# A graph network kernel: one operand of the narrow one-hot compare moves from PSUM to an SBUF table

### What does this kernel compute?

```python
def _gcn_layer(h_in, W, b, src, dst, norm, deg_inv, n):
    h = h_in @ W
    msg = h[src] * norm[:, None]
    agg = jax.ops.segment_sum(msg, dst, num_segments=n)
    return agg + h * deg_inv[:, None] + b
...
h = jax.nn.relu(_gcn_layer(x, W1, b1, src, dst, norm, deg_inv, n))
h = jax.nn.relu(_gcn_layer(h, W2, b2, src, dst, norm, deg_inv, n))
h = jax.nn.relu(_gcn_layer(h, W3, b3, src, dst, norm, deg_inv, n))
```

### Which lines change?

A new SBUF buffer `number` holds each of the numbers 0 to 127 eight times, as 16-bit floats. It is written once, before the first set, and the stage waits for it. The narrow one-hot compares with this buffer instead of the PSUM bank. The wide one-hot and the one-hot of the gathered rows still read PSUM.

```diff
@@ buffers of sum_edges, if build
+            number, number_made = buf("number", [P, P, HOT_SET], F16), sem("number_made")
@@ mark_lists
                     nc.vector.tensor_tensor(hot_lo[:, i % HOT_SETS, :, :],
                                             m.digits[:, 0, at].unsqueeze(1).to_broadcast([P, P, HOT_SET]),
-                                            scale_ps(P).unsqueeze(2).to_broadcast([P, P, HOT_SET]), ALU.is_equal)
+                                            number[:], ALU.is_equal)
                     nc.vector.tensor_tensor(hot_hi[:, i % HOT_SETS, :, :],
                                             m.digits[:, 1, at].unsqueeze(2).to_broadcast([P, HOT_SET, W]),
                                             scale_ps(W).unsqueeze(1).to_broadcast([P, HOT_SET, W]),
@@ in_groups
                 nc.vector.tensor_copy(scale_ps(W), m.iota_h[:]).then_inc(scale_made, 1)
                 dve.wait_ge(scale_made, 1)
                 if build:
+                    nc.vector.tensor_copy(number[:], m.iota_h[:, 0:P].unsqueeze(2).to_broadcast([P, P, HOT_SET]))\
+                        .then_inc(number_made, 1)
+                    dve.wait_ge(number_made, 1)
                     sets = built_tiles * groups_of // HOT_SET
```

### What did one profiled run look like?

The page is one execution under the profiler, slowest core; times in us unless marked ns, Lnnn a source line. Parts: engine busy times, 40 slices in busy tenths (PEclk is TensorE's granted clock), DMA queues, the critical chain, the costliest instruction groups (busy, mean ns, idle before and its releaser), DMA issues. The chain is left out here.

```text
span 2915.7 us, 43448 instructions
## 1 busy us (share of the span) xinstructions
PE 2346.3 (80%) x14233; PEld 1649.0 (57%) x14233; DVE 1566.4 (54%) x3005; ACT 1019.7 (35%) x2492; POOL 1368.3 (47%) x1583
## 2 busy tenths in 40 slices
PE   3926999999869999999699985999683507999940
PEld 3814666667645555544355532999653406999940
DVE  4887999999771111102211064555587844667742
ACT  3334555555520000001100013545384514555520
POOL 0056777777417777750376640000237562344444
PEclk9997999999989999999899987999895557999975
DMA  6046888888646767640599931000031112323228
GB/s 223 0 125 216 302 302 318 311 310 297 216 136 218 227 222 225 224 155 0 181 300 301 296 101 37 0 0 0 8 91 51 41 51 69 112 80 96 66 58 139
DMA packets 243375, 445.14 MB, mean 153 GB/s; under 512 B 39732, under 2 KB 201667, under 8 KB 238104
## 3 DMA queue, kind: packets, MB, share of 16 engines
q1 hardware_dynamic: 172250, 231.51, 24.4%
q0 software_dynamic: 56112, 138.46, 16.1%
q10 hardware_dynamic: 14864, 73.25, 6.7%
HBM read 332.19 MB, written 115.82 MB: 154 GB/s over the span
## 5 line engine op out<-in xcount | busy, mean ns | idle before, releaser
L873 POOL DMA_INDIRECT e_row_ring<-table,row_source x960 | 915.5, 954 | 558.1 <-issue 509.4
L977 PE MATMUL ps<-e_counts,x 128*128 128x512 f16 (+1 forms) x3920 | 1032.8, 378 | 45.6 <-DMA e_counts<-counts 43.4
L977 PEld LDWEIGHTS ps<-e_counts,x 128*128 128x128 f16 x3920 | 371.7, 98 | 243.9 <-DMA e_counts<-counts 44.3
L898 DVE TENSOR_TENSOR e_row_hot<-row_place,ps 128x1280 f16<-128x1280 f16 x96 | 142.3, 1485 | 574.9 <-PE ps L1012 574.7
L817 ACT CAST e_staging<-ps 128x392 f16<-128x392 f32 x640 | 307.8, 487 | 246.8 <-PE ps L968 224.8
L1012 PE MATMUL ps<-e_row_ring,e_row_hot 128*128 128x256 f16 (+1 forms) x1920 | 339.6, 265 | 7.5 <-DMA e_row_ring<-table,row_source 7.5
L911 DVE TENSOR_TENSOR e_hot_hi<-digits,ps 128x1568 f16<-128x1568 f16 x160 | 284.9, 1780 | 0.0
L1012 PEld LDWEIGHTS ps<-e_row_ring,e_row_hot 128*128 128x128 f16 x1920 | 185.6, 99 | 151.3 <-DMA e_row_ring<-table,row_source 10.0
L968 PEld LDWEIGHTS ps<-e_hot_hi,e_hot_lo 128*128 128x128 f16 x1280 | 178.3, 146 | 140.6 <-ACT e_staging L817 27.8
L968 PE MATMUL ps<-e_hot_hi,e_hot_lo 128*128 128x196 f16 x1280 | 218.5, 257 | 21.7 <-DVE e_hot_hi L911 15.8
L908 DVE TENSOR_TENSOR e_hot_lo<-digits,ps 128x1024 f16<-128x1024 f16 x160 | 194.8, 1218 | 50.0 <-PE ps L968 48.9
(11 more groups left out here) (406 smaller groups left out, 4504.6 us busy)
## 6 DMA issues: line engine op xcount, KB each, us to landing
e_counts<-counts SPq DMA_DIRECT2D x168, 896.0 KB
counts<-e_staging ACTq DMA_DIRECT2D x40, 1568.0 KB
exp_w<-in_ffn_w SPq DMA_DIRECT2D x16, 1024.0 KB
e_row_ring<-table,row_source POOLq DMA_INDIRECT x960
table<-x SPq DMA_DIRECT2D x98, 128.0 KB, 2.0
exp_rows<-slots SPq DMA_DIRECT2D x64, 128.5 KB, 2.3
heads_table<-proj_out SPq DMA_DIRECT2D x49, 130.0 KB, 2.5
x<-in_x SPq DMA_DIRECT2D x1, 6144.0 KB
```

The lines of the kernel that those rows point to most:

```text
L873: nc.gpsimd.indirect_dma_start(out=row_ring[:, x % (row_groups * G), :], out_offset=None, in_=table[:, :], in_offset=bass.IndirectOffsetOn ...
L898: nc.vector.tensor_tensor(row_hot[:, n % 2, :, :], m.row_place[:, listed(n // 2), first:first + half_tile].unsqueeze(2) .to_broadcast([P, ...
L977: mm = nc.tensor.matmul(block_ps(b, k), own[:, h, half_of(k, half)], ring[:, n % S, 0:tiles_of(b), h % L, :], start=(h == 0 and half == 0) ...
```

### What were the times without the change?

| | before |
|---|---|
| three runs, median (lowest to highest) | 2921.13 us (2920.4 to 2923.77) |
| profiled execution, its own time | 2917.39 us |
| its span | 2915.7 us |
| mean granted clock of TensorE | 0.908 of full |
| TensorE / VectorE / ScalarE / GpSimd busy, whole span | 80% / 54% / 35% / 47% |
| TensorE busy, 300 to 400 us | 98.74 us of 100, clock 1.00 |
| VectorE busy, 300 to 400 us | 92.71 us of 100 |
| GpSimd busy, 300 to 400 us | 74.04 us of 100 |
| DMA share, 300 to 400 us | 0.85, 301 GB/s |

### What happened to the run time?

Change in run time: +0.41%.

The kernel with the change took 2933.09 us in the median of six runs (2930.99 to 2938.08), against 2921.36 us (2919.54 to 2923.9) for the kernel before. The ratio is 1.0041, with a 95% interval of 1.0028 to 1.0054: slower by 11.7 us. The profiled execution took 2934.24 us, with a span of 2932.6 us.

A forecast was written before the change was run, and what follows sets the result against it. The prediction took TensorE as busy without pause in the steady part and GpSimd as nearly as full. It summed -5 us in the lead and +3 us for slower gathers to -2 us, forecasting 2919 us, range 2908 to 2934 us.

The forecast's parts named there:

- 5 us gained in the lead: Before the first product, 16 faster one-hot sets come sooner; only some 5 us come off before GpSimd's gather issue binds.
- 3 us lost to slower gathers: First edge sum: gathers beside two-SBUF-operand compares take 10 to 15 ns more on average, 4 to 7 us, partly hidden.
- The compare gets faster, from 1218 to about 686 ns: Narrow one-hot in the first edge sum: 532 ns less each at the degree stage's rate; the table costs about 0.65 us once.
- Little of the 85 us of vector time lies on the path: Steady part of the first edge sum: TensorE seldom waits for one-hots, which end only 15.8 us of its waits.
- GpSimd waited only 19.6 us for freed slots: Over the whole stage GpSimd was taken as nearly as full as TensorE, with only this wait for freed slots.
- The strongest way to the slower side: Each of 440 gathers pays 51 ns, 22 us; GpSimd's wait becomes TensorE's; about 2935 us. Slower by over 0.2%: chance 0.26.

### Why was the prediction wrong?

The main cause of the outcome: GpSimd's 440 indirect gathers took 16.3 us longer in sum (991 ns in the mean against 954), because the changed compare reads two operands from SBUF and a gather that starts during such a compare is held until 0.83 us after the compare's end. GpSimd was almost as full as TensorE in this stage, so most of it came out as time: 2933.09 us against 2921.36 us, 11.7 us more. With a compare as fast (687 ns, half of it left out) that reads one operand from PSUM, no gather was held and the kernel took 2918.37 us.

The prediction was 2919 us, no measurable change, from a sum of 5 us gained in the lead and 3 us lost to slower gathers. The time lies inside the stated range of 2908 to 2934 us, at its upper end, but it moved the other way and clear of the noise. Step by step:

- **The compare gets faster, from 1218 to about 686 ns, by the rate of the same operation in an earlier stage.** Right: 693 ns. The table cost 0.69 us once, against 0.65 us. The Trainium skill, page "VectorE: DVE Perf Modes", section "The perf-mode tier table (the rule you actually need)", gives a two-source operation twice the rate when both 16-bit operands lie in SBUF, and the single rate with one in PSUM; this trace agrees (1024 elements in 693 and in 1218 ns).
- **Little of the 85 us of vector time lies on the path.** Right: TensorE's waits for one-hots fell by 8.8 us only, and the vector engine's own idle time before the compare rose by 89.5 us.
- **Some 5 us come off the lead (the 16 steps before the first product), until GpSimd's issue of the gathers binds.** Not borne out. With the change the last store of the lead was issued at 265.91 us, before at 264.49 us. With the equally fast compare that reads PSUM the first product began at 276.21 us, before at 276.00 us, and the whole kernel gained 2.6 us (interval 0 to 5.5 us). The sum counted when a gather is issued, not when its rows have landed. In the kernel after, TensorE waited 4.98 us in the lead for the rows of a group of four whose last gather began at 238.89 us, and went on at 246.53 us; with the fast compare from PSUM it waited 4.15 us at the same place. Here is that wait in its timeline, with the gather and the store of a built tile that was issued before it:

```profile
238.43 0.33 ACTq L823 DMA_DIRECT2D counts<-e_staging  x1
...
238.89 0.96 POOL L874 DMA_INDIRECT e_row_ring<-table,row_source  x1 [0.30 <-issue]
...
246.53 0.61 PE L1016 MATMUL ps<-e_row_ring,e_row_hot 128*128 128x256 f16 x2 [4.98 <-DMA e_row_ring<-table,row_source]
```

  The 1.6 MB store stands right before it; that the store is what delayed the rows was not tried.
- **The two-operand compare costs 10 to 15 ns per gather, 4 to 7 us, of which the slots of the ring hide a part.** This step turned the sum: the mechanism was right and the term was mis-sized. Measured were 37 ns per gather and 16.3 us. The prediction took the 51 ns by which the gathers of the preparation exceeded the others (1005 against 954 ns) and let them pay for a fifth of the stage. But the excess is no rate per overlap, it depends on how much of the vector operation is still left when the gather starts. The trace of the kernel before shows it:

```profile
189.18 0.42 DVE L544 TENSOR_TENSOR x<-prep_ring,x 128x256 f16<-128x256 f32 x1
...
189.41 1.01 POOL L521 DMA_INDIRECT agg<-in_row_lists,row_index  x1 [0.30 <-issue]
```

  The gather ends at 190.42 us, 0.82 us after the vector operation's end at 189.60. It started with only 0.19 us of that operation left, so it lost 0.06 us, and eleven of the 22 gathers there are like it. A compare of 0.69 us can have much more left. In the kernel after, 52 gathers were held (one of them by the copy that makes the table), by 0.33 us on average, 16.9 us. An estimate from the figures of these traces: gathers start each 1.26 us, and one that starts in the first 0.5 us or so of a compare is held, so 0.4 gathers for each of 160 compares, 64 in all, by 0.28 us on average (0.52 us for the earliest, 0.05 us for the latest), 18 us. It comes close in sum, with more and shorter holds than the trace has. With the slow compare (1224 ns, both operands in SBUF) 146 gathers were held, by 0.51 us on average: 74.4 us of gather time and 68.3 us of time.
- **GpSimd waited only 19.6 us for freed slots, so it is nearly as full as TensorE.** Right as a reading, and not carried through to the sum. About half of that wait is one of 9.6 us around the first product, when the ring is full (it ends at 283.90 us), and it stayed (10.0 us after), because the lead got no shorter. The other 31 are of about 0.3 us, no longer than the gap before any gather. So there was little reserve. With 88 memsets on GpSimd alone, about 15 us and 31 us in sum, the time rose by 7.5 and by 23.1 us: some 8 us are hidden, everything beyond passes through. Of the holds, 4.6 us of 16.3 and 6.1 us of 74.4 did not come out as time; the 4.6 include what the faster compare gained by itself, 2.6 us.
- **The strongest way to the slower side: each gather pays the whole 51 ns, 22 us, and about 2935 us.** That was nearly the outcome in time, by the right engine and the right wait, and it had deserved the larger chance. The nearness of the number is in part luck: not every gather paid 51 ns, 52 of 440 paid 0.33 us each, and the prediction does not say what hides 8 us of the 22 (2921 + 22 would be 2943).

The two missed terms make up the miss. The sum had -5 us from speed and +3 us from slower gathers, -2 us in all. Speed alone gave -2.6 us, so of the measured +11.7 us about 14.3 us come from the held gathers.

Where the compare's second operand lies thus decides, and with two operands in SBUF its length: a short compare (about 0.69 us) with one SBUF operand gave 2918.4 us, a long one (1.22 us, the kernel before) 2921.4 us, a short one with two 2933.1 us, a long one with two 2989.3 us.

The Trainium skill, page "SBUF — State Buffer", section "SBUF: two separate sides", has VectorE and GpSimd share one pair of SBUF ports as an exclusive lock, which a vector operation with two SBUF inputs takes for its whole length against a GpSimd operation that reads SBUF. The trace agrees that the gather waits for the compare: held gathers end 0.82 to 0.83 us after the compare's end. The page has GpSimd's operation, if it starts first, keep the pair for its whole length too. There the measurement differs: a compare that started 0.13 us into a 0.95 us gather still took 0.69 us, and the gather its 0.95 us.

### What carries over to other kernels?

Before an operand of a vector operation moves from PSUM to SBUF, look at what GpSimd does at the same time: its indirect DMA waits out nearly every two-operand compare into which it starts, and the cost grows faster than the compare's length, as both the chance of a hold and the hold grow (0.69 us: 16 us over 440 gathers; 1.22 us, 1.8 times as long: 74 us, 4.6 times as much). An engine at 76% busy (0.95 of each 1.26 us) that shows 0.30 us of issue before each instruction is full, and its wait for another engine in one early stretch is not slack for the rest. When a mean in one stage is carried to another, look at the single instructions behind it first: the holds stood in the trace of the kernel before, at 0.82 us after an operation's end, and the mean of 1005 ns hid them. Time a vector engine saves on its own is worth nothing here beyond the few microseconds for which another engine waited on it, and even those went to the next wait, the landing of gathered rows.

### What did the runs show of the hardware?

- In these traces a gather that starts 0.03 us or more after a compare with two SBUF operands ends 0.82 to 0.83 us after the compare's end, for compares of 0.69 and of 1.22 us alike, or after its usual 0.95 us if that is later. A compare that starts later in the gather does nothing to it. So the gather seems to be sensitive only shortly after its start.
- The copy that makes the table reads one SBUF operand and writes SBUF, and a gather that started within it took longer too; this is the only case in these runs. In the kernel after the copy ran from 208.61 to 209.30 us, and the gather that started at 208.75 us ended 0.84 us after it (0.83 without the rounding of these rows):

```profile
208.61 0.69 DVE L920 COPY e_number<-iota_h 128x1024 f16<-128x1024 f16 x1
208.75 1.39 POOL L874 DMA_INDIRECT e_row_ring<-table,row_source  x1 [12.16 <-issue]
```

- A memset of 128 x 1 on GpSimd between two gathers is free: it fits into the 0.30 us between them, and 88 of them left the time at 2921.17 us.
